# A 6-expert mixture at the end of an audio tower: three sets of PSUM banks and buffers for the experts, the loop over blocks of tokens written out, and the last batch's router spread over more pairs

**Profiler page.** One profiled execution on the slowest core, in us unless ns is written; L12 is line 12 of the kernel. 1 busy time (PEld: TensorE's weight loads), 2 busy tenths in 40 slices (PEclk: granted clock), 3 DMA queues, 4 the chain that ended last, 5 costly groups with the idle time before them and its releaser, 6 DMA issues. The chain is left out here.

```text
span 1695.1 us, 34204 instructions
## 1 busy us (share of the span) xinstructions
PE 1550.0 (91%) x11598; PEld 1000.8 (59%) x11598; DVE 1053.0 (62%) x2087; ACT 724.8 (43%) x1269; POOL 559.7 (33%) x603
## 2 busy tenths in 40 slices
PE   2889999999997799999999999999987899999998
PEld 1556666666664467777777777778853333333333
DVE  4754445444345977777767677754657666666665
ACT  2231122122222146555545554566656455555554
POOL 2110001001006635203430344005954455555554
PEclk6999999999998899999999999999999999999999
DMA  7320110100004626203330333001222243343433
GB/s 195 104 87 22 30 30 10 35 25 14 1 1 108 166 65 127 65 15 76 94 83 6 73 92 88 6 19 36 82 85 88 90 129 113 115 122 112 124 113 92
DMA packets 142627, 124.45 MB, mean 73 GB/s; under 512 B 86613, under 2 KB 123949, under 8 KB 141485
## 3 DMA queue, kind: packets, MB, share of 16 engines
q1 hardware_dynamic: 127053, 110.62, 24.2%
q0 software_dynamic: 1152, 8.39, 1.6%
q10 hardware_dynamic: 14304, 3.81, 1.1%
HBM read 102.54 MB, written 5.28 MB: 64 GB/s over the span
## 5 line engine op out<-in xcount | busy, mean ns | idle before, releaser
L1187 DVE TENSOR_REDUCE region_c<-ps 120x1 f32<-120x512 f32 x336 | 225.5, 688 | 109.7 <-PE ps L1610 106.4
L870 ACT ACTIVATE region_c<-ps 128x720 f16<-128x720 f32 (+1 forms) x228 | 175.3, 769 | 274.9 <-PE ps L1640 274.9
L737 POOL TENSOR_TENSOR region_c<-region_c 128x480 f16<-128x480 f32 x198 | 216.9, 1096 | 221.9 <-ACT region_c L957 221.9
L1180 DVE TENSOR_TENSOR region_c<-ps,region_c 128x720 f16<-128x720 f32 (+1 forms) x228 | 206.1, 904 | 90.9 <-ACT ps L871 87.1
L1510 PE MATMUL ps<-region_k 128*128 128x360 f16 (+1 forms) x752 | 239.6, 319 | 5.2 <-ACT m L849 5.2
L1512 PE MATMUL ps<-region_k 128*128 128x360 f16 (+1 forms) x752 | 239.0, 318 | 0.0
L1511 PE MATMUL ps<-region_k 128*128 128x360 f16 (+1 forms) x752 | 238.7, 317 | 0.0
L657 POOL TENSOR_TENSOR vare<-mv,eps 120x6 f32<-120x6 f32 x20 | 4.0, 198 | 629.9 <-DVE mv L1112 629.9
L1657 PE MATMUL ps<-region_k,region_c 128*120 128x129 f16 (+1 forms) x1368 | 179.9, 221 | 0.0
L1658 PE MATMUL ps<-region_k,region_c 128*120 128x128 f16 (+1 forms) x1368 | 179.2, 220 | 0.0
L951 ACT ACTIVATE region_c<-ps 128x480 f32<-128x480 f32 x198 | 112.3, 570 | 153.8 <-PE ps L1736 123.2
(11 more groups left out here) (233 smaller groups left out, 2749.3 us busy)
## 6 DMA issues: line engine op xcount, KB each, us to landing
gates<-gates_dram SPq DMA_DIRECT2D x288, 120.0 KB, 2.7
region_c<-in_k SPq DMA_DIRECT2D x56, 256.0 KB, 2.7
region_c<-in_v SPq DMA_DIRECT2D x56, 256.0 KB, 3.0
region_k<-gates_dram SPq DMA_DIRECT2D x96, 120.0 KB, 2.8
region_c<-in_WcT POOLq DMA_DIRECT2D x8, 1024.0 KB, 5.9
region_c<-in_experts SPq DMA_DIRECT2D x18, 352.0 KB, 2.9
gates<-band_dram SPq DMA_DIRECT2D x26, 189.0 KB
region_k<-region_c SPq DMA_TRANSPOSE x120, 2.8
```

What stands on the lines that cost most here:

```text
L737: g.tensor_tensor(a_lo[u], ac[u], a_hi[u], ALU.subtract).then_inc(s["a_lo_ready"], 1)
L870: a.activation(halves(p_hi[u][0:parts]), st, ACT.Exp).then_inc(s["p_hi_ready"], 1)
L1180: v.tensor_tensor(halves(p_lo[u][0:parts]), two(2 * u, parts), halves(p_hi[u][0:parts]), ALU.subtract).then_inc(s["lo_ready"], 1)
L1187: v.tensor_reduce(mxk[:, r, bass.ds(c + 1, 1)], bank(bk, P), AX, ALU.max).then_inc(s["mx_free"], 1)
```

**Old kernel.**

- median of 3 runs: 1695.61 us (1694.96 to 1705.65)
- the profiled execution: its own time: 1696.94 us
- its span in the trace: 1695.1 us
- TensorE busy: 1550.0 us, 91% of the span
- VectorE, ScalarE, GpSimd busy: 1053.0, 724.8, 559.7 us
- first `up` matmul of block 0 starts: 1247.91 us from the span's start
- last `down` matmul of block 5 starts: 1689.65 us
- granted TensorE clock, 1440 to 1510 us: 1.00 of full speed
- busy in 1440 to 1510 us: TensorE, VectorE, ScalarE, GpSimd: 66.92, 44.20, 36.44, 36.57 us
- gate row: issue on SyncE, issue to landing: 0.469 us, 2.7 us (2.6 to 3.0)

**Reference program.**

```python
def _L1_ffn_ref(x, router_w, bias, shared_w_gate, shared_w_up, shared_w_down, w_gate, w_up, w_down):
    ...
    router_logits = jnp.einsum('bsd,ed->bse', x, router_w) + bias
    hg = jnp.einsum('bsd,efd->bsef', x, shared_w_gate)
    hu = jnp.einsum('bsd,efd->bsef', x, shared_w_up)
    shared_out = jnp.einsum('bsef,edf->bsd', jax.nn.silu(hg) * hu, shared_w_down)
    shared_out = shared_out / shared_w_gate.shape[0]
    router_probs = jax.nn.softmax(router_logits, axis=-1)
    topk_p, topk_i = jax.lax.top_k(router_probs, K)
    topk_p = topk_p / (jnp.sum(topk_p, axis=-1, keepdims=True) + 1e-09)
    ...
    hg = jnp.einsum('ecd,efd->ecf', expert_in, w_gate)
    hu = jnp.einsum('ecd,efd->ecf', expert_in, w_up)
    expert_out = jnp.einsum('ecf,edf->ecd', jax.nn.silu(hg) * hu, w_down)
    ...
    return shared_out + sparse.reshape(B, S, D)
...
    h = h + _L1_ffn_ref(_layernorm(h, axis=-1), L1_ffn_router_w, ...)
    return h
```

**Change tried.** Three sets of banks (0 to 5) and buffers take turns instead of two, so `up` of pair n+3 stands ahead of `down` of pair n, across the borders of blocks too. All 198 pairs are written out on every engine, with constants for addresses and waits. The block's sum lies in bank 6 for blocks 0, 1, 2 and 4 and in bank 7 for blocks 3 and 5; from block 2 on its transposes go into the bank that held the sum. Gate rows have three buffers in place of four, and a fetch waits for the gated product that read its buffer rather than for the product after it. The last batch's steps stand beside pairs 0 to 91 in place of 0 to 28. The buffers `out_cm`, `sg`, `a_hi`, `a_lo` and `fin` move to another part of SBUF.

```diff
+ALLP = (PAIRS + 1) * NMC
+SETS = 3
+
+GATED = [len([n for n in range(1, NSEQ) if n % SETS == u]) for u in range(SETS)]
...
-              ("pe", "fc", 0, 3, 2), ("dve", "fc", 0, 4, 3), ("pe", "fc", 1, 4, 3), ("dve", "fc", 1, 5, 4),
-              ("dve", "sum", 0, 6, 4), ("dve", "sum", 1, 7, 5), ("dve", "stats", 0, 8, 5), ("dve", "stats", 1, 9, 6),
-              ("dve", "stats", 2, 10, 6), ("act", "norm", 0, 12, 8), ("act", "norm", 1, 13, 8),
-              ("dve", "gamma", 0, 14, 9), ("dve", "gamma", 1, 15, 9), ("dve", "beta", 0, 16, 10),
-              ("dve", "beta", 1, 17, 10), ("dve", "add", 0, 18, 11), ("dve", "add", 1, 19, 11),
-              ("dve", "stats", 3, 20, 12), ("dve", "stats", 4, 21, 12), ("dve", "stats", 5, 22, 13),
-              ("act", "norm", 2, 24, 15), ("act", "norm", 3, 25, 15), ("pe", "x", 0, 26, 15), ("act", "x", 0, 27, 16),
-              ("pe", "x", 1, 28, 16), ("act", "x", 1, 29, 17), ("dve", "low", 0, 30, 17), ("dve", "low", 1, 31, 18),
-              ("pe", "logits", 0, 30, 17), ("dve", "logits", 0, 32, 19), ("act", "exp", 0, 33, 20),
-              ("dve", "exp", 0, 34, 21), ("dve", "top", 0, 35, 22), ("dve", "top", 1, 36, 22),
-              ("dve", "choose", 0, 37, 23), ("dve", "choose", 1, 38, 23), ("dve", "share", 0, 40, 24),
-              ("pe", "place", 0, 39, 23), ("dve", "place", 0, 42, 25), ("dve", "gates", 0, 44, 26),
-              ("pe", "gates", 0, 45, 26), ("act", "gates", 0, 46, 27), ("pe", "gates", 1, 46, 27),
-              ("act", "gates", 1, 47, 28)]
+              ("pe", "fc", 0, 3, 2), ("dve", "fc", 0, 4, 3), ("pe", "fc", 1, 4, 4), ("dve", "fc", 1, 5, 5),
+              ("dve", "sum", 0, 6, 8), ("dve", "sum", 1, 7, 10), ("dve", "stats", 0, 8, 13), ("dve", "stats", 1, 9, 16),
+              ("dve", "stats", 2, 10, 18), ("act", "norm", 0, 12, 20), ("act", "norm", 1, 13, 22),
+              ("dve", "gamma", 0, 14, 24), ("dve", "gamma", 1, 15, 26), ("dve", "beta", 0, 16, 28),
+              ("dve", "beta", 1, 17, 30), ("dve", "add", 0, 18, 32), ("dve", "add", 1, 19, 35),
+              ("dve", "stats", 3, 20, 38), ("dve", "stats", 4, 21, 41), ("dve", "stats", 5, 22, 43),
+              ("act", "norm", 2, 24, 45), ("act", "norm", 3, 25, 47), ("pe", "x", 0, 26, 49), ("act", "x", 0, 27, 50),
+              ("pe", "x", 1, 28, 51), ("act", "x", 1, 29, 52), ("dve", "low", 0, 30, 54), ("dve", "low", 1, 31, 56),
+              ("pe", "logits", 0, 30, 53), ("dve", "logits", 0, 32, 59), ("act", "exp", 0, 33, 61),
+              ("dve", "exp", 0, 34, 64), ("dve", "top", 0, 35, 68), ("dve", "top", 1, 36, 70),
+              ("dve", "choose", 0, 37, 73), ("dve", "choose", 1, 38, 76), ("dve", "share", 0, 40, 79),
+              ("pe", "place", 0, 39, 78), ("dve", "place", 0, 42, 83), ("dve", "gates", 0, 44, 87),
+              ("pe", "gates", 0, 45, 88), ("act", "gates", 0, 46, 89), ("pe", "gates", 1, 46, 90),
+              ("act", "gates", 1, 47, 91)]
...
+def sum_bank(c):
+
+
+    return 7 if c > 2 and c % 2 else 6
+
+
+def turn_bank(c):
+
+    return 7 if c < 2 else sum_bank(c)
...
-        ac = [region_c.take(MT) for _ in range(2)]
-        out_cm = region_c.take(MT)
+        ac = [region_c.take(MT) for _ in range(SETS)]
         assert region_c.at <= 2 * T
-        region_c.at = router_end
-        sg = [region_c.take(MT) for _ in range(2)]
-        a_hi = [region_c.take(MT, dtype=F16) for _ in range(2)]
-        a_lo = [region_c.take(MT, dtype=F16) for _ in range(2)]
-        fin = region_c.take(MT // P, C)[0:P]
         region_k.at = KSET
-        gt = [gates32[:, n * MT:(n + 1) * MT] for n in range(3)] + [region_k.take(MT)]
+        out_cm = region_k.take(MT)
+        sg = [region_k.take(MT) for _ in range(SETS)]
+        a_hi = [region_k.take(MT, dtype=F16) for _ in range(SETS)]
+        a_lo = [region_k.take(MT, dtype=F16) for _ in range(SETS)]
+        fin = region_k.take(MT // P, C)[0:P]
+        gt = [gates32[:, n * MT:(n + 1) * MT] for n in range(SETS)]
...
-            def spread(c, p4, u):
-
-                at = bass.ds(sp.snap(c * MT), MT) if not isinstance(c, int) else slice(c * MT, (c + 1) * MT)
+            def spread(c, n):
+
+                u = n % SETS
+                if c or n > SETS:
+
+                    sp.wait_ge(s["gated_ready"], PAIRS * c + n - SETS if n > SETS
+                               else PAIRS * (c - 1) + (30, 31, 32)[u])
                 for k in range(2):
-                    if isinstance(p4, int):
-                        row = gates_dram[8 * p4 + 2 * u + k:8 * p4 + 2 * u + k + 1, at]
-                    else:
-                        row = gates_dram[bass.ds(sp.snap(p4 * 8 + (2 * u + k)), 1), at]
-                    sp.dma_start(gt[u][64 * k:64 * k + 64, :], row.broadcast_to((64, MT))).then_inc(s_gt[u], 16)
-
-            sp.wait_ge(s["gates_out"], 16 * (B - 1))
-            for u in range(4):
-                spread(0, 0, u)
-            with sp.Fori(1, PAIRS // 4) as p4:
-                for u in range(4):
-                    sp.wait_ge(s["a_ready"], 4 * p4 + u - 2)
-                    spread(0, p4, u)
-            sp.wait_ge(s["gates_out"], 16 * B)
-            with sp.Fori(1, NMC) as c:
-                for p4 in range(PAIRS // 4):
-                    if p4 == 2:
+                    e = 2 * (n - 1) + k
+                    sp.dma_start(gt[u][64 * k:64 * k + 64, :],
+                                 gates_dram[e:e + 1, c * MT:(c + 1) * MT].broadcast_to((64, MT))
+                                 ).then_inc(s_gt[u], 16)
+
+            for c in range(NMC):
+
+                sp.wait_ge(s["gates_out"], 16 * ((c * MT + MT - 1) // T + 1))
+                for n in range(1, NSEQ):
+                    spread(c, n)
+                    if c and n == 8:
 
                         sp.wait_ge(s["fin_ready"], c)
-                        sp.dma_start(out_t[:, bass.ds(sp.snap(c * (MT // P) - MT // P), MT // P), :], fin
-                                     ).then_inc(s["fin_out"], 16)
-                    for u in range(4):
-                        sp.wait_ge(s["a_ready"], NSEQ * c + 4 * p4 + u - 2)
-                        spread(c, p4, u)
+                        sp.dma_start(out_t[:, (c - 1) * (MT // P):c * (MT // P), :], fin).then_inc(s["fin_out"], 16)
...
-            for n in range(NSEQ):
-                low_part(n, n % 2)
+            for n in range(ALLP):
+                low_part(n, n % SETS)
                 for k in range(2):
                     if (POST, B - 1, "stats", 3 * k + 2) in beside(B, "dve", pair=n):
                         power_of_variance(3 * B + 2 * (B - 1) + k + 1)
-            with pool.Fori(1, NMC) as c:
-                low_part(NSEQ * c, 0)
-                with pool.Fori(0, PAIRS // 2) as i:
-                    low_part(NSEQ * c + 2 * i + 1, 1)
-                    low_part(NSEQ * c + 2 * i + 2, 0)
...
             def chunk_done(c):
-                act.wait_ge(s["down_done"], 2 + NSEQ * (c + 1))
-                a.activation(out_cm, bank(6)[:, 0:MT], ACT.Copy, scale=1 / (A_SCALE * X_SCALE)
+                act.wait_ge(s["down_done"], SETS + NSEQ * (c + 1))
+                if c:
+
+                    act.wait_ge(s["out_ps"], c)
+                a.activation(out_cm, bank(sum_bank(c))[:, 0:MT], ACT.Copy, scale=1 / (A_SCALE * X_SCALE)
                              ).then_inc(s["out_cm_ready"], 1)
 
 
             silu(0, 0)
-            for n in range(NSEQ):
-                if n + 1 < NSEQ:
-                    silu(n + 1, (n + 1) % 2)
-                high_part(n, n % 2)
+            for n in range(ALLP):
+                c, m = n // NSEQ, n % NSEQ
+                if n + 1 < ALLP:
+                    silu(n + 1, (n + 1) % SETS)
+                if c and m == (0 if c < 3 else 1):
+                    chunk_done(c - 1)
+                high_part(n, n % SETS)
                 for x in beside(B, "act", pair=n):
                     step(*x)
-            chunk_done(0)
-            with act.Fori(1, NMC) as c:
-                n0 = NSEQ * c
-                silu(n0, 0)
-                with act.Fori(0, PAIRS // 2) as i:
-                    silu(n0 + 2 * i + 1, 1)
-                    high_part(n0 + 2 * i, 0)
-                    silu(n0 + 2 * i + 2, 0)
-                    high_part(n0 + 2 * i + 1, 1)
-                high_part(n0 + PAIRS, 0)
-                chunk_done(c)
+            chunk_done(NMC - 1)
...
-            def product(n, u, m, turn, k):
-
-                gated = bank(3 * u + 1)[:, 0:MT]
+            def product(n, u, m, turn):
+
+                gated = bank(2 * u + 1)[:, 0:MT]
                 dve.wait_ge(s["up_ps"], n + 1)
-                dve.wait_ge(s_gt[k], 32 * turn + 32)
-                v.scalar_tensor_tensor(out=gated, in0=gated, scalar=A_SCALE / X_SCALE ** 2, in1=gt[k],
+                dve.wait_ge(s_gt[u], 32 * turn)
+                v.scalar_tensor_tensor(out=gated, in0=gated, scalar=A_SCALE / X_SCALE ** 2, in1=gt[u],
```

(104 more changed lines are left out.)

**Outcome.** New time over old: 0.9722, so faster.

The changed kernel takes 1649.6 us (median of 4 runs, 1647.7 to 1657.64) beside 1696.64 us for the kernel before. The ratio is 0.9722, with a 95% interval of 0.9681 to 0.9763: 47 us or 2.8% faster. The profiled execution took 1647.7 us, with a span of 1645.9 us.

The account below looks back on a forecast made before the run. The prediction took TensorE to bound the experts: 1695.6 us less 41 us of stalls in blocks 1 to 5 and 21 us in block 0 gives 1633.6 us, predicted as 1634 us with a range of 1624 to 1652.

Parts of the forecast that it names:

- TensorE bounds the experts: Blocks 1 to 5: the same point of a block returns every 69.4 us; an unstalled pair takes 1.82 us.
- a block could take 60.9 us: Per block: 33 pairs at 1.82 us would take 60.1 us, with 0.8 us of transposes 60.9.
- 8.2 of the 8.5 missing microseconds: Blocks 1 to 5: 8.5 us a block are small stalls, nearly all expected back, 5 x 8.2 = 41 us.
- the loop's turns: Inner loop: stalls of about 0.19 us a pair at its turns and at `down` just after the f16 parts.
- the border: Between blocks: some 2.5 to 3 us lost where the last two pairs drain with no `up` beside them.
- a gain of 21 us: Block 0: gain from its waits of 8.7 us ahead of `up` and 10.8 ahead of `down`; about 4 us stay.
- a third set would absorb the router's steps: Router steps crowding VectorE between pairs, spread over 92 pairs, still have to be done, but a third set absorbs them.
- put at 1.32 us: VectorE, first 92 pairs: 1.32 us of products and about 0.3 us of router steps a pair.
- milder rival: First 92 pairs: VectorE falls behind in bursts, which would leave 10 to 15 us; no separate chance given.
- all 8.7 us of idle time ahead of `up` in block 0: Block 0: TensorE stood idle 8.7 us ahead of `up` because VectorE had not freed the bank.
- the stated range: Whole kernel: 1624 to 1652 us around a forecast of 1634 us.
- the strongest way to the other side: Gate rows slower than about 4.8 us make every pair wait, ending near 1700 us; called unlikely, no separate chance given.

**Why the prediction was right in its direction and 16 us too low.**

**What made the kernel faster.** The main cause is that the blocks of tokens are written out, with `up` running on from block to block, instead of run as a hardware loop of two pairs. With two sets of banks kept and the router's steps left where they were, the rest of the change took a later block from 69.4 to 62.9 us and the kernel to 0.9812 of its time, 32 of the 47 us. Of the 6.5 us a block, 4.5 came from the 15 rounds of the inner loop, each 4.02 us for two pairs against 3.72 written out; the turn itself was 0.19 us of each round, a gap of 0.38 to 0.43 us from matmul to matmul where 0.20 is the rule. The other 2 us came at the border between blocks. That kernel also had one gate buffer fewer and other places for some buffers; these were not undone one by one. The third set gave another 1.6 us a block (63.0 to 61.3), and 0.5 to 0.6% of the time in all: 0.9812 to 0.9759 with the router packed, 0.9785 to 0.9722 with it spread. Spreading the router gave the rest, 0.3 to 0.4% or about 5 us, which the intervals of the times do not separate from nothing.

**The blocks without the router: right.** The prediction said that TensorE bounds the experts, that a block could take 60.9 us, and that 8.2 of the 8.5 missing microseconds would come back. The block went from 69.4 to 61.3 us, 8.1 us, and is thus within 0.4 us of what its 33 pairs at 1.82 us and 0.8 us of transposes need. The prediction put the loss at the loop's turns, at `down` and at the border, and the runs found it there. The Trainium skill ("TensorE: Matmul & The Clock Gate", "Wait — 56ns, not 53.3ns?") says that back-to-back matmuls at full clock start N / 2.4 GHz plus about 2.5 ns apart; for 480 columns this comes to 202.5 ns, an estimate. The traces agree: nine of them took 1.82 us, 202 ns each.

**The blocks beside the router: wrong by 16 us.** The prediction gave block 0 a gain of 21 us and blocks 1 and 2 the full 8.2 us each, 37 us in all, because a third set would absorb the router's steps. Blocks 0 to 2 gained 21.8 us (234.2 to 212.5). Block 0 alone gained 23.8, and the miss is in blocks 1 and 2, to which much of the router moved: block 1 became 3.4 us longer and block 2 gained 1.4. The step that failed is that the third set absorbs the router's steps, and behind it VectorE's cost of a pair, put at 1.32 us, the busy time of its two products. When VectorE is behind, its cycle is 1.62 us: it waits for its own product before it signals on a second semaphore that the bank is free, which left it idle for 0.21 us each time. 92 pairs of 1.62 us and 25 us of router steps are 174 us of VectorE's time. TensorE needs 177 us there, 167 for 92 pairs and 9 for the router's own matmuls. With 1.32 us a pair VectorE would have 30 us to spare; with 1.62 it has 3, and so it does not catch up between bursts. A run shows it that changed nothing but this: VectorE sends no second signal, and TensorE and ScalarE wait for the count of finished products. The cycle fell to 1.32 us, blocks 0 to 2 to 202.0 us, the kernel to 0.9661 of the time before, about 10 us faster than the changed kernel, while the later blocks stayed at 61.3 us. About 7 of the 16 missing microseconds are this cycle. The prediction had named "VectorE falls behind in bursts, 10 to 15 us" as its milder rival, and that is the one that came.

A smaller slip stands in the same step. The prediction read all 8.7 us of idle time ahead of `up` in block 0 as waits for a bank; 1.4 us of them stand ahead of the block's first matmul, wait for an earlier step of VectorE, and are still there in the changed kernel.

The total stayed 2 us inside the stated range with some help from elsewhere: blocks 3 to 5 gained 25.9 us where 24.6 were forecast, and by luck 1.6 us came ahead of the experts, which the change does not touch.

**Half clock: not foreseen.** In the traced execution TensorE ran at half clock for 6.8 us, from 1362.7 to 1369.5 us, and lost up to 3.4 us. The clock fell during the last of the router's fp32 logits matmuls, while TensorE was busy. The kernel before shows no such stretch at the same matmuls at 1300 us. Of the five changed and partly changed kernels three had one that began during these matmuls or within 1 us of them in their traced execution, of 3.4 or 6.8 us, and two had none. Why it comes in one execution and not in another was not tested. It is part of the missing time, and may explain part of the spread of the changed kernel's runs (1647.7 to 1657.64 us).

**Three gate buffers: the strongest way to the other side did not come.** The fear was that gate rows would come too late with three buffers, at a price of a wait per pair. A gate row still landed 2.8 us after its issue (2.7 before). From 1460 to 1640 us VectorE waited for gate rows four times, 1.4 us in all, and blocks 3 and 4 at 61.3 us leave no room for a wait per pair, nor for a visible price of the code of 198 written-out pairs.

**What is left open.** Of the 16 us, the cycle of VectorE and the half clock account for about 10. The other 5 were not traced to a cause by a run. Without that second signal TensorE still waits 4.5 us for GpSimd and VectorE in blocks 0 to 2. The longest wait of the changed kernel, 1.31 us at 1383.88, comes after two table loads of ScalarE of 1.28 us each, and six router steps of VectorE take over 1 us each; none of these was taken away.

**What to carry to other kernels.**

Price an engine that hands its result on by its cycle when it is behind, from start to start, and not by the busy time of its instructions: a wait for one's own result ahead of a release costs idle time in every round, and letting the consumers count the results themselves removes it. A hardware loop of 4 us paid 0.2 us at each turn on TensorE, so write out a loop whose body is short and whose engine has no other slack. When work moves to other blocks, count its price in those blocks too. Another set of buffers helps little against bursts when the engine that bursts is nearly as loaded as the one that must not stop.

**What the runs showed of the hardware.**

VectorE's router step that compares 120x384 fp32 values and writes f16 took 1132 ns in the changed kernel, while a GpSimd product ran beside it. Timelines of VectorE and of GpSimd in the changed kernel:

```profile
1409.69 1.13 DVE L1288 TENSOR_SCALAR region_c<-region_c 120x384 f16<-120x384 f32 x1
```

```profile
1409.51 1.10 POOL L745 TENSOR_TENSOR region_k<-region_c,region_k 128x480 f16<-128x480 f32 x1 [0.53 <-ACT region_k L960]
```

In the kernel without VectorE's second signal the same step started before GpSimd's product:

```profile
1398.29 0.36 DVE L1289 TENSOR_SCALAR region_c<-region_c 120x384 f16<-120x384 f32 x1
```

```profile
1398.37 1.23 POOL L745 TENSOR_TENSOR region_k<-region_c,region_k 128x480 f16<-128x480 f32 x1 [1.23 <-ACT region_k L961]
```

There the step took 0.36 us, and GpSimd's instruction 1.23 in place of 1.10 us: in each pair the one that started second took longer. The Trainium skill ("SBUF — State Buffer", "Who interferes with whom") says that VectorE and GpSimd share a pair of SBUF ports under an exclusive lock, and names `tensor_scalar` among the operations that can take it. The trace agrees: a step of 0.36 us took 1.13 when it started 0.18 us after a GpSimd instruction of 1.10. All six single router steps of over 1 us in the changed kernel started while a GpSimd instruction ran, so a part of the 25 us of router steps is probably waiting for the port; no run took GpSimd's instructions away to show how much.
